# Preparation of a fused attention block and recurrence: keys and values only, queries per tile, first tile by key chunks

### Which function is being tuned?

```
ada = t_emb @ w_ada + b_ada
sh_msa, sc_msa, g_msa, sh_mlp, sc_mlp, g_mlp = jnp.split(ada, 6, axis=-1)
xn = layer_norm(logmap0(x))
xm = expmap0(xn * (1 + sc_msa) + sh_msa)
q = _to_heads(plin(xm, w_q, b_q))      # k and v alike
qt, kt, vt = (logmap0(q), logmap0(k), logmap0(v))
scores = jnp.einsum('bhqd,bhkd->bhqk', qt, kt) / math.sqrt(HD)     # 16 heads of 16
attn = jax.nn.softmax(scores, axis=-1)
out_h = expmap0(jnp.einsum('bhqk,bhkd->bhqd', attn, vt))
attn_out = plin(_from_heads(out_h), w_o, b_o)
...                                    # gate, mobius_add, layer norm, 256-1024-256 feed forward, mobius_add
x = x + layer(x)
h = tanh(x_t @ Wx + b + h @ Wh)        # over 1024 tokens, one after the other
return x + hs
```

### What does the change do?

Preparation makes keys and values only (a 512-wide product). Layer-norm statistics are taken for 4 tiles first and for 12 later, with x loaded in the same two parts. The modulation is made after the transpose, by four ScalarE instructions per pair with scale and shift per partition; sums of squares for the clip are made by a product with a column of ones. The transposed modulated tiles stay in SBUF, and `query` makes the queries of tile n + 3 from them in the main walk (slots 8 to 12 and 23, 24); those of tiles 0 and 1 are made in the preparation. The first tile's attention runs by chunks of 128 keys inside the preparation (chunks 0 to 6 in pairs 3 to 7, chunk 7 behind the last pair), eight heads to a score bank, and the walk starts at n = -2. The other modulation rows and the feed-forward weights come later.

```diff
+CHUNKS = {3: (0, 1), 4: (2, 3), 5: (4,), 6: (5,), 7: (6,)}
+FIRST = 4
...
-    for n in range(-3, TILES + 1):
+    for n in range(-2, TILES + 1):
...
-def parts(n, t, att, post):
-
-    if t < TOK - LEAD and live(n + 2):
+def parts(n, t, att, post, query):
+
+    if t < TOK - LEAD and n + 2 >= 1 and live(n + 2):
         att(n + 2, t + LEAD)
+    if n + 3 >= 2 and live(n + 3):
+        query(n + 3, t + LEAD)
...
+Q_PE, Q_BIAS, Q_SQUARE, Q_SUM, Q_FACTOR, Q_SCALE = 20, 21, 22, 23, 24, 35
...
+            def query(i, L):
+
+                if L == Q_FACTOR:
+                    pool.wait_ge(s["qn_v"], i + 1)
+                    pool.wait_ge(s["qs_a"], i + 1)
+                    squares, inverse = nq[:, i % 2, 0, :], nq[:, i % 2, 1, :]
+                    link(g.tensor_scalar(squares, squares, TINY, None, ALU.max))
+                    power(inverse, squares, 1, H + 1)
+                    g.tensor_scalar(inverse[:, H:H + 1], inverse[:, H:H + 1], RHO * RADIUS, RHO, ALU.mult, ALU.min)\
+                        .then_inc(s["qf_g"], 1)
...
+            def modulated(m):
+
+                act.wait_ge(s["t1_pe"], 2 * m + 2)
+                for c in range(DC):
+                    for b in range(B):
+                        src = t_bank[:].rearrange("p (e c t) -> p e c t", e=2, c=DC)
+                        ins = a.activation(t1T[:, 2 * m:2 * m + 2, c, b * TOK:(b + 1) * TOK],
+                                           src[:, :, c, b * TOK:(b + 1) * TOK], ACT.Identity,
+                                           bias=modT[:, 0, c, b:b + 1], scale=modT[:, 1, c, b:b + 1])
+                ins.then_inc(s["t1T_a"], 1)
...
+            def first_exp(kc, u):
+
+                k = 4 * kc + u
+                act.wait_ge(s["s_pe"], k + 1)
+                wait(act, s["av0_pe"], k - 1)
+                a.activation(probs0[:, u % 2, :], s_bank[u % 2][:, :], ACT.Exp).then_inc(s["p_a"], 1)
 
             def prepare(m, left):
                 if left:
-                    turned(m + 1)
+                    modulated(m + 1)
+                if m == 0:
+                    query(1, Q_SQUARE)
+                for kc in CHUNKS.get(m, ()):
+                    for u in range(4):
+                        first_exp(kc, u)
+                if left == 2 and m > 0:
+                    normal(m + 2)
+                if left:
+                    sums(m + 1)
...
-            N = 3 * H
+            N = 2 * H
...
-                v.scalar_tensor_tensor(y[:, e, 0:512], y_bank[e][0][:, :], c1[:, e:e + 1], bqkv[:, 0:512],
-                                       ALU.mult, ALU.add)
-                v.scalar_tensor_tensor(y[:, e, 512:768], y_bank[e][1][:, 0:D], c1[:, e:e + 1], bqkv[:, 512:768],
+                v.scalar_tensor_tensor(y[:, e, :], y_bank[e][:, :], c1[:, 2 * m + e:2 * m + e + 1], bkv[:],
                                        ALU.mult, ALU.add).then_inc(s["y_v"], 1)
+
+            def query(i, L):
+
+                bk = s_bank[i] if i < 2 else b_bank
+                if L == Q_BIAS:
+                    dve.wait_ge(s["q_pe"], i + 1)
+                    wait(dve, s["q1_a"], i - 1)
+                    v.scalar_tensor_tensor(qw[:, i % 2, :], bk[:, 0:D], c1[:, i:i + 1], bq[:], ALU.mult, ALU.add)\
+                        .then_inc(s["qw_v"], 1)
+                if L == Q_SUM:
+                    dve.wait_ge(s["qs_a"], i + 1)
+                    wait(dve, s["fq_v"], i - 1)
+                    v.tensor_reduce(nq[:, i % 2, 0, 0:H], qsq[:].rearrange("p (h d) -> p h d", d=HD), AX_X, ALU.add)\
+                        .then_inc(s["qn_v"], 1)
...
-                link(v.tensor_scalar(fac[:, :, 0, :], fac[:, :, 0, :], 1.0 / math.sqrt(HD), None, ALU.mult))
-                for e in range(2):
-                    yq, fq = head(e, 0)
-                    v.tensor_tensor(qf[:, bass.ds(2 * m + e, 1), :].rearrange("p a (h d) -> p (a h) d", h=H),
-                                    yq, fq, ALU.mult).then_inc(s["q_v"], 1)
...
+            def query(i, L):
+
+                if L == Q_PE:
+                    bk = s_bank[i] if i < 2 else b_bank
+                    if i >= 2:
+                        wait(pe, s["yo_v"], i - 1)
+                    for c in range(DC):
+                        mm = product(bk[:, 0:D], t1T[:, i, c, :], wq[:, c, :], c == 0, c == DC - 1)
+                    mm.then_inc(s["q_pe"], 1)
...
+            def first_chunk(kc):
+
+                first_scores(kc, 0)
+                first_scores(kc, 1)
+                first_outputs(kc, 0)
+                first_scores(kc, 2)
+                first_outputs(kc, 1)
+                first_scores(kc, 3)
+                first_outputs(kc, 2)
+                first_outputs(kc, 3)
 
             def prepare(m, left):
                 if left:
                     project(m + 1)
+                for kc in CHUNKS.get(m, ()):
+                    first_chunk(kc)
...
+            pairs(pe, prepare)
+            first_chunk(KC - 1)
```

More of the change, by code:

```diff
@@ L200, in build @@
         bh = sb("bh", [P, D // QUAD])
-        mod = sb("mod", [P, 6 * D])
+        mod = sb("mod", [P, 4 * D])
+        modT = sb("modT", [P, 2, DC, B])
+        wq = sb("wq", [P, DC, D])
+        bq = sb("bq", [P, D])
+        qw = sb("qw", [P, 2, D])
+        qsq = sb("qsq", [P, D])
+        nq = sb("nq", [P, 2, 2, H + 1])
+        fq = sb("fq", [P, 2, H])
         bo = sb("bo", [P, D])
@@ L236, in build @@
         hist_flat = hist[:].rearrange("p c n -> p (c n)")
[L237 to L240, removed]
+        ysq = (ysq0, hist_flat[:, 0:2 * D])
+        kf = (kf0, hist_flat[:, 2 * D:3 * D])
+        rest = (rest0, hist_flat[:, 3 * D:4 * D])
+        stack = tuple(buf.bitcast(BF16).rearrange("p (h a d) -> p h a d", h=H, a=PARTS)
+                      for buf in (stack0, hist_flat[:, 4 * D:7 * D]))
+        probs0 = xp_buf[:, 0:4 * D].rearrange("p (g n) -> p g n", g=2)
         oT, y1, y1T, junk_a, xin, wa, wb, junk_v, x1, xo, aT, oat, wc, xhold = carve(
@@ L312, in _ @@
         def _(sp):
-            for h, arrived in enumerate((s["x_in"], s["x2_in"])):
+            for tiles, arrived in ((slice(0, FIRST), s["x_in"]), (slice(FIRST, TILES), s["x2_in"])):
                 for b in range(B):
                     src = x[b].rearrange("(i t) d -> t i d", t=TOK)
[L316 to L321, removed]
+                    sp.dma_start(x_all[b * TOK:(b + 1) * TOK, tiles, :], src[:, tiles, :]).then_inc(arrived, 16)
+                if tiles.start == 0:
+                    for n, w in enumerate((w_k, w_v)):
+                        sp.dma_start(wkv[:, :, n * D:(n + 1) * D],
+                                     w.rearrange("(c p) n -> p c n", p=P)).then_inc(s["wkv_in"], 16)
+            sp.dma_start(wq[:], w_q.rearrange("(c p) n -> p c n", p=P)).then_inc(s["wq_in"], 16)
+            for dst, w in ((wo, w_o), (wx, w_x)):
                 sp.dma_start(dst[:], w.rearrange("(c p) n -> p c n", p=P)).then_inc(s["w_in"], 16)
@@ L325, in _ @@
                 sp.dma_start(wh[32 * j:32 * j + 32, :, :], whv[j]).then_inc(s["w_in"], 16)
+            sp.wait_ge(s["ada_done"], 1)
+            for dst, w in ((wf1, w_f1), (wf2, w_f2)):
+                sp.dma_start(dst[:], w.rearrange("(c p) n -> p c n", p=P)).then_inc(s["wf_in"], 16)
+            sp.dma_start(bf1[:], rows_of(b_f1).broadcast_to([P, FF])).then_inc(s["wf_in"], 16)
             sp.wait_ge(s["gmem"], 2)
@@ L446, in prepare @@
                     pool.wait_ge(s["v_g"], 2 * m + e + 1)
[L447 to L451, removed]
+                if m == 0:
+                    query(0, Q_FACTOR)
+                    query(1, Q_FACTOR)
+            logs(0, 0, FIRST)
+            restart()
             clips(0)
-            modulate(1)
+            logs(1, FIRST, TILES - FIRST)
             restart()
@@ L522, in slot @@
             def slot(n, t):
-                parts(n, t, lambda i, l: None, post)
+                parts(n, t, lambda i, l: None, post, query)
                 if t == TOK - 1:
@@ L546, in _, with logs @@
                     .then_inc(s["b_in"], 16)
-            act.wait_ge(s["st_v"], 2)
-            a.activation(scal[:, 6, :], scal[:, 5, :], ACT.Tanh).then_inc(s["st_a"], 1)
+            def logs(part, o, n):
+                act.wait_ge(s["st_v"], 2 * part + 2)
+                a.activation(scal[:, 6, o:o + n], scal[:, 5, o:o + n], ACT.Tanh).then_inc(s["st_a"], 1)
             def normal(m):
+                if m == 2:
+                    act.wait_ge(s["st_g"], 4)
                 for e in range(2):
@@ L570, in squares @@
-            def squares(m):
-                for e in range(2):
-                    act.wait_ge(s["y_v"], 2 * m + e + 1)
-                    wait(act, s["red_v"], 2 * m + e - 1)
-                    a.activation(ysq[e][:], y[:, e, :], ACT.Square).then_inc(s["sq_a"], 1)
+                    i = 2 * m + e
+                    a.activation(xn[:, e, :], x_all[:, i, :], ACT.Identity, bias=beta_all[:, i:i + 1],
```

(224 more changed lines are left out.)

305 lines of the change are left out of this document (147 added, 158 removed).

### What does the profiler show before the change?

The page is one execution under the profiler, slowest core; times in us unless marked ns, Lnnn a source line. Parts: engine busy times, 40 slices in busy tenths (PEclk is TensorE's granted clock), DMA queues, the critical chain, the costliest instruction groups (busy, mean ns, idle before and its releaser), DMA issues.

```text
span 1359.5 us, 76644 instructions
## 1 busy us (share of the span) xinstructions
PE 1195.9 (88%) x34963; PEld 763.5 (56%) x34963; DVE 637.4 (47%) x2405; ACT 658.5 (48%) x2178; POOL 394.5 (29%) x1345
## 2 busy tenths in 40 slices
PE   2688688899999999999999999999999999988887
PEld 0344366565656565656565656565656566644433
DVE  3599912244444444444545454545454545444322
ACT  0355466555555555545454545555555555532211
POOL 2645402332323232323232323232323232323200
PEclk9888899799999999999999999999999999999999
DMA  9000000000000000000000000000000000000000
GB/s 252 1 1 0 1 6 4 2 12 8 12 10 11 9 10 10 10 10 11 10 11 9 11 10 11 10 11 10 11 10 10 11 10 10 10 10 8 5 8 6
DMA packets 15895, 19.75 MB, mean 15 GB/s; under 512 B 3538, under 2 KB 14930, under 8 KB 15571
## 3 DMA queue, kind: packets, MB, share of 16 engines
q1 hardware_dynamic: 13680, 12.07, 3.2%
q10 hardware_dynamic: 1890, 2.79, 0.8%
HBM read 10.66 MB, written 2.10 MB: 9 GB/s over the span
## 4 chain that ended last, share of the span: by engine, by line
PE 49%; DVE 25%; ACT 13%; issue 7%; POOL 4%; DMA 1%; SPq 0%; DVEq 0%; ACTq 0%; POOLq 0%
PE bank L1221 23%; DVE bank L1006 10%; ACT hist L713 6%; PE bank L1129 6%; PE bank L1142 5%; PE bank L1152 5%; ACT xp_buf L632 4%; PE bank L1075 4%; PE bank L1063 3%; POOL scal L377 2%; DMA xp_buf<-in_x_dram 1%; PE bank L1069 1%; DVE work L1015 1%; DVE nw L822 1%; DVE qf L846 1%
## 5 line engine op out<-in xcount | busy, mean ns | idle before, releaser
L1006 DVE STREAM_TRANSPOSE bank<-bank 128x64 f32<-128x64 f32 x1024 | 271.4, 265 | 570.8 <-PE bank L1221 562.8
L1221 PE MATMUL bank<-wh,hist 128*16 128x64 f32 x16384 | 427.7, 222 | 73.9 <-ACT hist L713 46.4
L713 ACT ACTIVATE hist<-bank 128x4 f32<-128x4 f32 x1024 | 178.8, 175 | 543.4 <-DVE bank L1006 535.6
L1221 PEld LDWEIGHTS bank<-wh,hist 128*16 128x16 f32 x16384 | 254.7, 96 | 292.5 <-ACT hist L713 256.5
L632 ACT ACTIVATE xp_buf<-bank 128x512 f32<-128x512 f32 x512 | 302.1, 594 | 14.8 <-PE bank L1129 13.1
L1142 PE MATMUL bank<-xp_buf,vals 128*17 128x64 f32 x8192 | 233.3, 223 | 1.1 <-issue 0.7
L1129 PE MATMUL bank<-qT,kT 96*128 96x64 bf16 x4096 | 210.5, 195 | 16.7 <-ACT xp_buf L632 7.8
L1129 PEld LDWEIGHTS bank<-qT,kT 96*128 96x128 bf16 x4096 | 157.4, 99 | 61.5 <-ACT xp_buf L632 33.6
L1075 PE MATMUL bank<-ident_bf 128*128 128x128 bf16 (+3 forms) x705 | 179.4, 309 | 2.5 <-DVE mod L785 2.5
L1152 PE MATMUL bank<-wf,work 128*32 128x256 f32 x2048 | 160.1, 386 | 3.3 <-ACT work L675 3.3
L1142 PEld LDWEIGHTS bank<-xp_buf,vals 128*17 128x17 f32 x8192 | 139.2, 98 | 27.9 <-issue 3.3
(11 more groups left out here) (193 smaller groups left out, 1130.9 us busy)
## 6 DMA issues: line engine op xcount, KB each, us to landing
xp_buf<-in_x_dram SPq DMA_DIRECT2D x4, 512.0 KB, 13.8
wf<-in_L_cond_w_f_dram SPq DMA_DIRECT2D x2, 1024.0 KB, 13.3
work<-in_x_dram SPq DMA_DIRECT2D x32, 64.0 KB, 2.3
work<-work SPq DMA_DIRECT2D x16, 128.0 KB, 2.0
out_dram<-work SPq DMA_DIRECT2D x64, 32.0 KB, 1.6
qf<-in_L_cond_w_ada_dram ACTq DMA_DIRECT2D x2, 768.0 KB
bf<-in_L_cond_b_f_dram ACTq DMA_DIRECT2D x1, 512.0 KB, 12.8
work<-in_L_cond_w_q_dram SPq DMA_DIRECT2D x1, 256.0 KB, 16.9
```

What stands on the lines that cost most here:

```text
L713: a.activation(hist[:, :, ROWS * (t + 1):ROWS * (t + 1) + B], z[:, 64:128].rearrange("p (c r) -> p c r", c=2)[:, :, B * m:B * m + B], ACT. ...
L1006: v.transpose(z[:, 64:128], z[:, 0:64]).then_inc(s["tr_v"], 1)
L1221: mm = t_.matmul(z[32 * j:32 * j + ROWS, 0:64], hist[:, c, base:base + ROWS], wh[:, c, 64 * j:64 * j + 64], start=False, stop=(c == 1 and ...
```

### How fast was the old version?

| what | value |
|---|---|
| time, median of 3 | 1364.1 us |
| the profiled execution, its time and its span | 1361.28 us, 1359.5 us |
| TensorE matmul (PE) busy | 1195.9 us (88%) |
| VectorE (DVE) busy | 637.4 us (47%) |
| ScalarE (ACT) busy | 658.5 us (48%) |
| GpSimd (POOL) busy | 394.5 us (29%) |
| mean granted TensorE clock | 0.976 |

### What was expected?

VectorE was taken to bound the preparation's pairs and TensorE the main walk. The terms summed as 1364 - 12 - 12 - 26 + 10 = 1324 us, 8 in 10 between 1300 and 1345 us.

### What happened to the run time?

Run time went up by 2.2%.

Four runs after the change took 1394.35 us (median; 1392.39 to 1398.04), four before it 1363.69 us. The ratio is 1.0224, with a 95% interval of 1.0206 to 1.0243: 2.2% slower.

The account below looks back on a forecast made before the run.

Parts of the forecast that it names:

- four terms: Whole kernel: start 12 us saved, preparation's pairs 12 saved, first tile's attention 26 saved, main walk 10 lost.
- the walk's term: Main walk: each query adds eight matmuls, 0.6 us, and VectorE passes; 10 us lost over 14 tiles.
- the pairs' term: Preparation's eight pairs: 28 us saved by less VectorE work, 16 us eaten by key chunks' exponentials, 12 us remaining.
- TensorE bounds it: Main walk: TensorE sets the pace, since over 64 us the recurrence matmuls waited only 2.9 us.
- The sentence on the way to a slower kernel: Main walk pushed 3 us per tile, 42 us; pairs and start save nothing, 26 us gain left: 1380 us; slower 0.03.
- VectorE bounds them: Preparation's pairs: VectorE sets their 15.3 us each, so lighter VectorE work was estimated to save 3.5 us per pair.
- The start: Up to the first head norm's reduction: statistics of four tiles first shorten the chain of small logs, 12 us saved.
- The stretch from the last key turn to the first output copy: First tile's attention running alone: 32 us shrinks to one chunk and a query split, 6 us; 26 us saved.

### Why was the prediction wrong?

The forecast was 1324 us, 40 us faster. The kernel came out 30.7 us slower. Of its four terms two came out near their size, and two were wrong: the walk's by 30 us and the pairs' by 45 us.

**The main cause of the slowdown is where the queries' inverse root stands in GpSimd's program order.** The walk makes one tile's queries per 64 slots, and the root over 17 columns takes 3.10 us on GpSimd. It stands directly ahead of the layer norm's logs of another tile, where GpSimd had 1.93 us to spare before the change. VectorE then waits 1.94 us per tile for those logs, and the recurrence's transpose waits behind it. With the root cut to one column in its old place (the roots of the 16 heads left out) it took 1362.2 us, a ratio of 1.000. The edits take 29.6 and 29.4 us off the recurrence, so this one place is worth the whole net slowdown. Without it the kernel is as fast as before and no faster: most of what is missing from the 40 us lies in the pairs. Of the 2.44 us per tile that the cut root saved, about 1.9 us is the late transpose in the place shown (2.87 us in place of 1.01). The next four steps there take 1.08 to 1.42 us, mostly at the lower clock; that they make up the rest was not measured apart.

The Trainium skill, page "PSUM — Partial Sum Buffer", section "Engine vs sequencer instructions", calls the queues of ScalarE, VectorE and GpSimd strict FIFO. The trace agrees: the logs' input is ready at 430.00 us, and they begin at 432.17 us, 0.08 us after the query's last operation ended. The Trainium skill, page "TensorE: Matmul & The Clock Gate", section "What's actually happening", says that the throttled state is the default and that activity releases it. The trace agrees: the granted clock is 1.00 up to the idle stretch, 0.50 from 438 to 440 us behind it, and 1.00 again from 442 us on, after windows from 436 us in which TensorE was busy throughout.

**The step that failed in the walk's term** was "TensorE bounds it", with eight matmuls and VectorE passes as the only price, 10 us. GpSimd's part of the query was left out, though the profile before showed its power operation at 2.95 us for 16 columns:

```profile
27.67 2.95 POOL L377 TENSOR_TENSOR scal<-scal,halves 128x16 f32<-128x16 f32 x1
```

What the term did count came out at its size: with the root out of the way the recurrence takes 1089 us against 1078 us, 11 us more. Its parts are not shown to be right. Matmuls were most of the forecast price (0.6 us for each of 14 tiles), while leaving out seven of the query's eight took some 3.6 us off; how the rest divides between the VectorE and ScalarE passes was not taken apart. The sentence on the way to a slower kernel had 3 us per tile, against 3.2 us measured, but for the wrong engines, TensorE and VectorE in place of GpSimd: that its number fits is luck.

**The step that failed in the pairs' term** was "VectorE bounds them", carried over from the profile before. It forecast 12 us saved; the pairs took 32.8 us more (26.5 to 32.8 us in the four profiles with the same preparation, against the one profile before). VectorE's work did shrink: a head reduction fell from 938 to 672 ns, and of the 123 us from 52 to 175 us VectorE is busy 64.7 us, where it was 108.2 us. But the bound moved. The chain of work that ends last now goes through ScalarE's modulation, TensorE's projection, the sums and the filler matmuls, whose results are not used. Projections take about 6.3 us there against 3.43 us at full clock, and the fillers, which stood off the chain before, take 3.2 us on it. Without any of the key chunks (the first tile's attention, 128 keys at a time) the pairs still took 132.0 us against 123.6 us; of these 8.4 us, 5.84 us are what the products for the later modulation rows take on the chain there (as long as after the change, from 43.58 to 49.42 us); before the change they ran ahead of the pairs and beside the chain. The chunks then add in series: run behind the pairs they took 28.9 us, the pairs fell from 156.4 to 132.0 us, and the time stayed at 1395.8 us. So the first tile's attention was moved, not hidden. Moving the fillers ahead of the projection (1388.7 us, one run) or dropping them (1393.4 us) returned nothing beyond the 8 us by which the end of this stage differs between profiles of the same preparation. As far as the chains show, what one piece gains another loses to the clock: with the fillers moved, the projection fell to 3.43 us and the key turns rose from 1.06 to 1.95 us; with the fillers dropped, the granted clock of the pairs fell from 0.83 to 0.74. A run with all of these pieces at full clock was not made, so how much of the pairs' growth is the clock stays open.

**What held, in size.** The start was forecast 12 us shorter and was 15.2 us shorter; a part of that is a move, since the modulation products named above now lie in the first pair. The stretch from the last key turn to the first output copy fell by 24.3 us, where 26 us had been forecast. The 2.5 us given back before the recurrence go with the root as well: that stage took 64.0 to 65.5 us in the five profiles with the root in its place, and 62.3 and 63.4 us with it cut or moved, against 63.0 us before. All that lies ahead of the recurrence gave 4.2 us together in this profile, and up to 14.2 us in the others with the same preparation, in place of 50 us.

### What carries over to other kernels?

When work moves into a tuned loop, list its operations on every engine, and for each engine ask what stands right behind the new operation in program order and how long the engine waited there before; 3.1 us were free 17 slots later (one run) and cost 2.4 us per tile where they were put. When a change lightens the engine that bounds a stage, work out the next chain before the gain is counted, and put work into that stage as hidden only if it isn't on that chain.

### What was not expected of the hardware?

GpSimd's power operation grows by the column, and fast: 0.56 us for 1 column, 0.73 for 2, 1.05 for 4, 2.30 for 12 and 3.11 for 17, about 0.16 us for each further one on 128 partitions. VectorE scales 256 columns of the queries in 0.40 us. Two of these groups, after the change:

```profile
L403 POOL TENSOR_TENSOR c1t<-c1t,halves 128x2 f32<-128x2 f32 x8 | 5.8, 729 | 0.7
...
L403 POOL TENSOR_TENSOR scal<-scal,halves 128x12 f32<-128x12 f32 x2 | 4.6, 2296 | 0.2
```

One idle stretch of 2.11 us of TensorE was followed by windows at a granted clock of 0.84, 0.50 and 0.80; with the root cut to one column all windows of 2 us over the same place (420 to 444 us) show 1.00.
